# A transformer block with routed experts: 39 blocks for 40, another order around the second norm, and all stacked loads on one queue

**Trace summary.** One profiled execution on the slowest core, in us unless ns is written; L12 is line 12 of the kernel. 1 busy time (PEld: TensorE's weight loads), 2 busy tenths in 40 slices (PEclk: granted clock), 3 DMA queues, 4 the chain that ended last, 5 costly groups with the idle time before them and its releaser, 6 DMA issues.

```text
span 663.2 us, 18308 instructions
## 1 busy us (share of the span) xinstructions
PE 494.5 (75%) x5739; PEld 403.2 (61%) x5770; DVE 465.6 (70%) x1417; ACT 394.2 (59%) x767; POOL 337.6 (51%) x486
## 2 busy tenths in 40 slices
PE   5678887788778787578867675584987988887851
PEld 3467676677667676456756555453785766765631
DVE  5488999988988998778688865746554545554544
ACT  3386777667766775355656533474875656675640
POOL 4144544544354544275688577324046676666642
PEclk9699999988988998798799676685999989999985
DMA  4785345644563556153381114502333333333039
GB/s 137 139 146 120 104 83 98 138 101 84 85 134 86 100 87 135 53 96 86 68 195 42 37 46 140 152 26 69 73 72 70 67 70 71 66 59 76 18 104 278
DMA packets 165166, 63.17 MB, mean 95 GB/s; under 512 B 115011, under 2 KB 157783, under 8 KB 165092
## 3 DMA queue, kind: packets, MB, share of 16 engines
q1 hardware_dynamic: 157792, 53.22, 37.8%
q0 software_dynamic: 4640, 8.48, 4.1%
q10 hardware_dynamic: 2660, 0.53, 0.5%
HBM read 28.40 MB, written 25.38 MB: 81 GB/s over the span
## 4 chain that ended last, share of the span: by engine, by line
PE 38%; DVE 21%; issue 17%; POOL 9%; ACT 6%; DMA 3%; another core or an unknown queue 3%; SPq 2%; DVEq 1%; ACTq 1%; POOLq 0%
PE bank L1367 11%; PE bank L1380 8%; POOL listed L548 3%; DVE p_lo L358 3%; PE bank L1212 3%; DVE O_tok L929 2%; DVE m_bf L944 2%; POOL rstd L537 2%; PE bank L1344 2%; PE bank L1203 2%; ACT h L769 2%; DVE st L836 2%; PE bank L1302 1%; ACT V_hi L755 1%
## 5 line engine op out<-in xcount | busy, mean ns | idle before, releaser
L1033 DVE TENSOR_TENSOR h_lo<-h,h_hi 128x512 f16<-128x512 f32 x112 | 77.2, 691 | 50.2 <-ACT h_hi L772 34.9
L707 ACT ACTIVATE p<-bank 128x512 f32<-128x512 f32 x128 | 76.3, 596 | 57.7 <-POOL p_lo L358 21.0
L769 ACT ACTIVATE h<-bank 128x512 f32<-128x512 f32 x112 | 65.7, 587 | 65.2 <-PE bank L1367 35.0
L944 DVE TENSOR_REDUCE m_bf<-bank 128x4 bf16<-128x512 f32 x128 | 86.8, 679 | 17.4 <-issue 8.5
L1380 PE MATMUL bank<-W_hi,h_hi 128*128 (+1 forms) x448 | 85.2, 223 | 18.5 <-DVE h_lo L1033 14.5
L632 POOL DMA_INDIRECT results<-y_sb,row_info x80 | 86.2, 1078 | 23.0 <-issue 22.2
L1380 PE MATMUL bank<-W_lo,h_hi 128*128 (+1 forms) x448 | 84.5, 223 | 5.8 <-issue 5.8
L1380 PE MATMUL bank<-W_hi,h_lo 128*128 (+1 forms) x448 | 84.4, 223 | 5.0 <-issue 5.0
L548 POOL DMA_INDIRECT listed<-rows_of,row_no x64 | 64.4, 1006 | 41.4 <-DVE row_no L917 25.3
L712 ACT ACTIVATE p_hi<-p 128x512 f16<-128x512 f32 x128 | 80.6, 630 | 5.5
L358 POOL TENSOR_TENSOR p_lo<-p,p_hi 128x512 f16<-128x512 f32 x48 | 56.6, 1180 | 53.0 <-ACT p_hi L712 52.8
(11 more groups left out here) (207 smaller groups left out, 1394.2 us busy)
## 6 DMA issues: line engine op xcount, KB each, us to landing
k_rows<-k_parts SPq DMA_DIRECT2D x32, 256.0 KB, 3.0
Ks<-k_rows SPq DMA_DIRECT2D x64, 128.0 KB
w_in<-in_L_ffn_experts_w SPq DMA_DIRECT2D x16, 256.0 KB
yt<-results SPq DMA_DIRECT2D x16, 256.0 KB, 5.0
ctx_in<-in_ctx SPq DMA_DIRECT2D x15, 256.0 KB
Qs<-q_rows SPq DMA_DIRECT2D x60, 64.0 KB
x_all<-in_x SPq DMA_DIRECT2D x16, 128.0 KB, 3.0
q_rows<-q_parts SPq DMA_DIRECT2D x16, 128.0 KB
```

The lines of the kernel that those rows point to most:

```text
L707: act.activation(p32[:, s % 2, :], T_ps[s % 2][:, :], ACT.Exp, scale=XSCALE).then_inc(exp_done, 1)
L769: act.activation(h32[k % RING][:, :], U_ps[k % RING][:, :], ACT.Silu, scale=1.0 / WSCALE).then_inc(silu_done, 1)
L944: dve.tensor_reduce(m_bf[:, slot, :], M_ps[s % 2][:, :].rearrange("p (n k) -> p n k", k=SK), AX.X, ALU.max).then_inc(max_done, 1)
L1033: dve.tensor_tensor(h_lo[k % RING][:, :], h32[k % RING][:, :], h_hi[k % RING][:, :], ALU.subtract).then_inc(hlo_done, 1)
```

**Starting point.**

- time, median of 3 runs: 666.48 us (665.05 to 666.54)
- profiled execution: 665.02 us, span 663.2 us
- TensorE matmul busy: 494.5 us (75%)
- VectorE busy: 465.6 us (70%)
- ScalarE busy: 394.2 us (59%)
- GpSimd busy: 337.6 us (51%)
- 60 to 400 us (attention): VectorE 288.6 of 340 us, TensorE 261.2, ScalarE 215.3, GpSimd 182.4
- 560 to 600 us (routed blocks): TensorE 32.8 of 40 us, GpSimd 26.3, ScalarE 24.4, VectorE 20.3
- granted TensorE clock, 60 to 400 us: 0.90

**Task.**

```python
x = x + xattn(_layernorm(x), ctx, ctx, ...)   # 16 heads of 8; output normed again, gamma, beta
x = x + attn(_layernorm(x), ...)              # one head of 128, causal
xf = _layernorm(x)
shared = silu(xf @ shared_w1.T) @ shared_w2.T
top_k_gates, top_k_idx = jax.lax.top_k(xf @ gate_w.T, 2)        # softmax over the two
selected = einsum('ted,te->td', einsum('teh,edh->ted', silu(h), experts_w2), gates)
x = x + shared + selected
```

**Modification.** The number of routed blocks becomes 39 in the place of 40 (the worst case, no longer rounded up to a multiple of eight), so the last group of the loops has seven blocks; on GpSimd it stands behind the loop instead of in it. Since 39 is odd, the two accumulators of the shared groups behind the blocks change places. On VectorE the sum for x2 stands in front of the normalisation of x1, in the same slot. On GpSimd `x1b` moves from slot 5 to slot 7, behind that normalisation. The first loads of the stacked queries are issued by SP behind those of the keys, and no longer by ScalarE.

```diff
-BLOCKS = -(-((2 * T + E * (BR - 1)) // BR) // 8) * 8
+BLOCKS = (2 * T + E * (BR - 1)) // BR
 LB = 8
+GROUPS = -(-BLOCKS // LB)
+LAST_LB = BLOCKS - (GROUPS - 1) * LB
...
+        def shared_y(g):
+            return g % 2 if g < BEFORE else (g + BLOCKS) % 2
...
                 stack_keys(sp, r)
-                if h > 0:
-                    if h < 2:
-                        sp.wait_ge(zeroed, h + 1)
-                    sp.wait_ge(q_written, 48 * h + 48)
-                    stack_queries(sp, r, stacked)
+                if h < 2:
+                    sp.wait_ge(zeroed, h + 1)
+                sp.wait_ge(q_written, 48 * h + 48)
+                stack_queries(sp, r)
...
                     if s == 5 and valid(h - 1):
                         root("x1", h - 1)
-                        pool.wait_ge(x1_done, h)
+                    if s == 0 and valid(h - 3):
+                        root("x2", h - 3)
+                    if s == 7 and valid(h - 1):
+                        pool.wait_ge(normed["x1"], (h - 1) * 2 + 2)
                         pool.tensor_tensor(x1b[1 - r][:, :, :], x1[1 - r][:, :, :],
                                            bcast[:, 1:2, :].broadcast_to([P, 2, D]), ALU.add).then_inc(x1b_done, 1)
-                    if s == 0 and valid(h - 3):
-                        root("x2", h - 3)
...
-            scatter(0)
-            with pool.Fori(1, BLOCKS // LB) as i:
-                scatter(i)
+            scatter(0, LB)
+            with pool.Fori(1, GROUPS - 1) as i:
+                scatter(i, LB)
+            scatter(GROUPS - 1, LAST_LB)
...
-                act.wait_ge(zeroed, 1)
-                act.wait_ge(q_written, 48)
-                stack_queries(act, 0, first_queries)
...
-                    if s == 6 and valid(b):
-                        need(dve, mm["x1T"], b)
-                        normalise("x1", b, x1[1 - r], x1n)
...
                             last.then_inc(x2_done, 1)
+                    if s == 6 and valid(b):
+                        need(dve, mm["x1T"], b)
+                        normalise("x1", b, x1[1 - r], x1n)
...
-                            if not isinstance(hm, int) or hm > 0:
-                                pe.wait_ge(stacked, hm * (32 * CB) + 16 * CB)
-                            else:
-                                pe.wait_ge(stacked, 16 * CB)
-                                pe.wait_ge(first_queries, 16 * CB)
+                            pe.wait_ge(stacked, hm * (32 * CB) + 32 * CB)
```

More of the change, by code:

```diff
@@ L277, in perceiver @@
         q_written, k_written, stacked = sem("q_written"), sem("k_written"), sem("stacked")
-        first_queries = sem("first_queries")
         zeroed = sem("zeroed")
@@ L376, in stack_keys, with stack_queries @@
                 eng.dma_start(Ks[r][ROWS_B * b:ROWS_B * (b + 1), :, :], k_from[b]).then_inc(stacked, 16)
-        def stack_queries(eng, r, done):
+        def stack_queries(eng, r):
             q_from = q_rows[r].rearrange("h x i a (b q) -> b (x i a) h q", b=CB)
             for b in range(CB):
-                eng.dma_start(Qs[r][ROWS_B * b:ROWS_B * (b + 1), :, b, :], q_from[b]).then_inc(done, 16)
+                eng.dma_start(Qs[r][ROWS_B * b:ROWS_B * (b + 1), :, b, :], q_from[b]).then_inc(stacked, 16)
+        def shared_y(g):
+            return g % 2 if g < BEFORE else (g + BLOCKS) % 2
         def one(n):
@@ L484, in _, with fetch @@
             sp.wait_ge(listed_done, 16 * 2 * NT)
-            def fetch(i):
-                for b in range(LB):
+            def fetch(i, blocks):
+                for b in range(blocks):
                     need(sp, scattered[b % RING], i * (32 * LB // RING) + 32 * (b // RING - 1))
@@ L494, in fetch @@
                                  ).then_inc(loaded[b], 16)
-            for i in range(BLOCKS // LB):
-                fetch(i)
+            for i in range(GROUPS):
+                fetch(i, LB if i < GROUPS - 1 else LAST_LB)
             for r in range(RING):
-                sp.wait_ge(scattered[r], 32 * (BLOCKS // RING))
+                sp.wait_ge(scattered[r], 32 * len(range(r, BLOCKS, RING)))
             res = results.rearrange("(n t p) d -> p n t d", p=P, n=2)
@@ L623, in _, with scatter @@
                 send_next()
-            def scatter(i):
-                for b in range(LB):
+            def scatter(i, blocks):
+                for b in range(blocks):
                     pool.wait_ge(y_done, i * LB + BEFORE + b + 1)
@@ L772, in unit, with routed @@
                 act.activation(h_hi[k % RING][:, :], h32[k % RING][:, :], ACT.Copy).then_inc(hhi_done, 1)
-            def routed(i, end):
-                for b in range(LB):
+            def routed(i, blocks):
+                for b in range(blocks):
                     for q in range(BU):
@@ L785, in _ @@
                 unit(n, n)
[L786 to L789, removed]
+            routed(0, LB)
+            with act.Fori(1, GROUPS - 1) as i:
+                routed(i, LB)
+            routed(GROUPS - 1, LAST_LB)
             for n in range(N1, NU):
@@ L1048, in shared_out @@
                 tiles = x_all[:, g * GT:g * GT + GT, :]
-                dve.scalar_tensor_tensor(tiles, Y_ps[g % 2][:, :].rearrange("p (t d) -> p t d", d=D), 1.0 / WSCALE, tiles,
+                dve.scalar_tensor_tensor(tiles, Y_ps[shared_y(g)][:, :].rearrange("p (t d) -> p t d", d=D), 1.0 / WSCALE, tiles,
                                          ALU.mult, ALU.add).then_inc(y_done, 1)
@@ L1063, in routed_in, with routed @@
                 dve.tensor_tensor(tiles, tiles, buf[:, 0, :, :], ALU.add).then_inc(routed_added, 1)
-            def routed(i, first, end):
-                for b in range(LB):
+            def routed(i, first, blocks):
+                for b in range(blocks):
                     for q in range(BU):
@@ L1121, in _ @@
             shared_before(EARLY * CH, N0)
[L1122 to L1125, removed]
+            routed(0, True, LB)
+            with dve.Fori(1, GROUPS - 1) as i:
+                routed(i, False, LB)
+            routed(GROUPS - 1, False, LAST_LB)
             adds = {N1 + CH + 1: (0,), N1 + CH + 2: (1, 2), N1 + CH + 3: (3, 4, 5, 6)}
@@ L1130, in _ @@
                 if n == N1 + 1:
-                    block_out(BLOCKS // LB - 1, LB - 1)
+                    block_out(GROUPS - 1, LAST_LB - 1)
                 elif (n - N1) % CH == 1:
@@ L1385, in shared_up @@
             def shared_up(n):
-                g, c = (n // CH) if n < N0 else BEFORE + (n - N1) // CH, n % CH
+                g, c = divmod(n, CH) if n < N0 else divmod(n - N1 + BEFORE * CH, CH)
                 tokens = slice(g * GT * P, (g + 1) * GT * P)
@@ L1391, in shared_down @@
             def shared_down(n):
-                g, c = (n // CH) if n < N0 else BEFORE + (n - N1) // CH, n % CH
+                g, c = divmod(n, CH) if n < N0 else divmod(n - N1 + BEFORE * CH, CH)
                 if c == 0:
                     need(pe, y_done, g - 1 + (BLOCKS if n >= N1 else 0))
-                down(n, n, lambda _: slice(E * HID + c * P, E * HID + c * P + P), Y_ps[g % 2], U_N, c == 0, c == CH - 1)
+                down(n, n, lambda _: slice(E * HID + c * P, E * HID + c * P + P), Y_ps[shared_y(g)], U_N, c == 0, c == CH - 1)
             def weights_of(j):
@@ L1413, in routed @@
             def routed(i, end):
-                for m in range(LB * BU):
+                blocks = LAST_LB if end else LB
+                for m in range(blocks * BU):
                     b, q = (m + AHEAD) // BU, (m + AHEAD) % BU
-                    if q == 0 and not (end and b >= LB):
+                    if q == 0 and not (end and b >= blocks):
                         col[i * LB + b] = weights_of(i * LB + b)
-                    if end and b >= LB:
-                        shared_up(N1 + m + AHEAD - LB * BU)
+                    if end and b >= blocks:
+                        shared_up(N1 + m + AHEAD - blocks * BU)
                     else:
@@ L1455, in _ @@
             shared_before(EARLY * CH, N0)
-            for i in range(BLOCKS // LB):
-                routed(i, i == BLOCKS // LB - 1)
+            for i in range(GROUPS):
+                routed(i, i == GROUPS - 1)
             for n in range(N1, NU):
```

**Estimate beforehand.** The prediction gave three places each its own limit, with VectorE the fullest engine in the attention loop. Start, loop and routed stage summed as 2.5 + 3 + 3.7 = 9.2 us, so 657.3 us, range 649 to 663.

**After the run.** Faster: a run takes 2.2% less time than it did.

| | before | after |
|---|---|---|
| time, median of 10 runs each | 664.72 us (654.56 to 667.96) | 645.48 us (641.86 to 648.21) |
| ratio | | 0.9779 (95% interval 0.9728 to 0.9831) |
| span of the profiled execution | 663.2 us | 637.1 us |
| its mean granted TensorE clock | 0.889 | 0.899 |
| VectorE, TensorE busy | 465.6, 494.5 us | 459.6, 484.3 us |

By the ratio the kernel is faster by 2.2%, which is 14.7 us of 664.7; the two medians lie 19.2 us apart. The interval, 1.7 to 2.7%, leaves no doubt that it is faster, but not that it is so by more than 2%. 9.2 us had been forecast. The ratio is taken over fast executions alone, those within 1.5% of the fastest of their kernel, which leaves out six of the ten before and none after.

A forecast was written before the change was run, and what follows sets the result against it.

The forecast's parts named there:

- The start: Before the first scores: without issuing query loads, ScalarE evacuates pair 1's queries about 3 us earlier; counted as 2.5 us.
- The doubt: At the start: SP issues the queries about 1 us later than ScalarE did, so their landing may take some gain back.
- The attention turns: Attention loop, VectorE fullest: reordering x2 sum and x1b saves 0.2 us net per turn, 15 turns: 3 us.
- The mutual stretching: In each attention turn: VectorE's normalisations into x1n and GpSimd's x1b and p_lo hinder each other; x1n takes 1.86 us.
- The block: Routed stage: the last scatter, the result loads and the end come one block earlier, saving 3.7 us.
- The way to the other side: Stretch moves to xn, GpSimd's wait costs 10.5 us over 15 turns, start gives nothing: 673 us; slower overall had 0.05.

**Why the prediction was right in direction and too small in size.**

By the ratio, 0.9779 of 664.7 us is 650.0 us, just inside the forecast range of 649 to 663; the median measured, 645.5 us, lies below it. 9.2 us were forecast and 14.7 came.

**The main cause.** The largest part of the gain is the new order around the second norm, and within it the place of one GpSimd instruction, x1b (0.73 us). With the new order alone the kernel took 651.3 us, ratio 0.9821, 11.9 us less. With x1b moved behind the normalisations into x1n, and nothing else, the ratio was 0.9881 and 0.9874 on two chips; with VectorE's new order alone it was 0.9961 and 0.9973. That much is shown. How x1b's move pays is not shown in full. It does two things: p_lo, the low part of the probabilities, for which TensorE and then ScalarE wait, no longer stands behind x1b, and x1n ends some 0.4 us earlier. With x1b left in its old place and merely held back until x1n was written, the ratio was 1.0008: x1n was then ready earliest of all (TensorE stood 4.5 us for it in place of 20.1), but p_lo came late (ScalarE stood 48.6 us for it in place of 29.3). So delaying p_lo costs about what an early x1n gives. Which of the two pays in the move, or in what shares, no run separates.

**The start (forecast 2.5 us): right, slightly low.** ScalarE had stood 5.21 us before its evacuation, in part to issue the queries' loads. With only those loads moved to SP the kernel gained 0.56%, 3.7 us; the first scores came 2.8 us earlier. The doubt, that loads issued later would land too late, did not come true: nothing of the gain was lost before the first normalisation of x1.

**The attention turns (forecast 3 us, measured 11.9): this is the term that was mis-sized.** The prediction took 0.2 us net per turn for 15 turns. In turns at full clock that was close: six turns that ran so both before and with the new order alone got 0.31 us shorter each. The mutual stretching was also as read there: beside GpSimd's x1b and p_lo the two normalisations into x1n take 1.86 us, beside p_lo alone 1.44, alone 0.60, and with the whole new order xn grew from 0.58 to 1.05. But its sum priced the stretch, and the stretch is not what pays: with the sum first alone x1n was as short as with x1b's move (1.43 and 1.44 us), for a third of the gain or less. The prediction had in hand that p_lo would start 0.8 us earlier, and gave it no price; nor did it price when x1n ends. In one of the later turns, in which GpSimd also sends the listed rows at about 1 us each, ScalarE sat idle 2.43 us for p_lo before, 2.29 with the sum first alone, 1.48 after and 1.07 with x1b's move alone.

The page "SBUF — State Buffer" of the Trainium skill, section "Who interferes with whom", says that VectorE in a two-port mode and GpSimd exclude each other from a shared pair of ports for a whole instruction. The 0.60, 1.44 and 1.86 us agree that the two hinder each other, but not that it lasts for the whole of each instruction: x1b, p_lo and the x1n pair took 1.99 us from the first start to the last end (230.16 to 232.15 us before), where their lengths undisturbed, 0.73, 1.15 and 0.60, add up to 2.48. The same section says that an instruction outside those modes with at most one input in SBUF does not contend; the sum for x2 takes its other input from PSUM, and it did stay at 0.60 us beside x1b.

**The block (forecast 3.7 us): not settled.** The full change has the ratio 0.9779, the same with 40 blocks 0.9808: 1.9 us, with overlapping intervals. In the traces before and after the blocks take 7.2 us less, 3.8 for the interval that is gone and 0.09 for each of the other 38. Part goes again at the end: from the last block's result to the issue of the result loads it is 5.39 us before and 6.40 after, since the last two results now come 2.3 us apart and GpSimd's two scatters of one block take about 2.7. Against the trace of the change with 40 blocks the blocks take 7.6 us less and the end 1.6 more. Single traces show some 6 us, then, and the repeated runs 1.9.

**The way to the other side (forecast 673 us).** It had GpSimd held back by its new wait for x1n. The wait exists, 4.6 us in 11 turns, but it stands behind p_lo and delays only x1b and xb; the profile shows no instruction that waited for x1b. The same wait in front of p_lo is the kernel with x1b held: its last six turns took 157.4 us, 3.5 more than before.

**What stays open.** Of the reorder's 11.9 us, 2.8 can be placed: nine turns at 0.31 us. There are two candidates for the rest. The first is the six later turns. They took 153.9 us before and 154.7 with the queries' loads alone moved, against 148.3 with the new order alone, 149.9 with x1b's move alone and 147.3 after, all at a granted clock of 0.82 or 0.83. But they took 147.7 us with the sum first alone, which gained 0.3 to 0.4% in all, and 148.7 in the old order with zero products added, both at 0.86 to 0.87. One trace of each does not settle it. The second is the half-clock stretches in the nine turns before them. Two traces with the old order have four each, two traces with the sum first three and two; the five with x1b behind x1n have two, two, one, one and none, and the one with x1b held has one. A turn with one is 0.7 to 1.5 us longer. Zero products in TensorE's wait left one and brought 0.35%. Over all runs the reorder did not change the mean granted clock (0.8983 against 0.8974), which is taken over the whole kernel and does not say in which stage the stretches fall.

**What to carry to other kernels.**

An instruction that nothing urgent waits for may still delay one that is waited for, if it stands ahead of it in its engine's order: look at what is behind it, try the move, and time it by itself. A price read from turns at full clock, here 0.31 us in each of nine, covered only a quarter of what the executions gained. An instruction that is stretched by its neighbour is not yet a cost: removing the whole stretch, at the price of delaying the urgent instruction, brought nothing. And a stage of one trace is weak evidence where the granted clock differs: the later turns looked alike in a kernel that gained 0.4% and in one that gained 1.3%.

**What the runs showed of the hardware.**

Stretching moves with the neighbour. The xn pair takes 0.58 us with little beside it, 0.79 beside xb, 1.05 beside x1b and xb, and 1.67 when p_lo starts before it (x1b held). GpSimd's own instructions hardly grow beside these normalisations (x1b 0.73 to 0.80, p_lo 1.15 to 1.25). They do beside VectorE's own p_lo, which reads two arrays: at 339.66 us before, xb took 1.22 us in place of 0.73, and VectorE's p_lo, beside GpSimd's p_lo and xb, 1.66 in place of 0.68.

TensorE's granted clock fell to its lower level, 1.2 GHz, for stretches of 3.4 us within turns in which the engine never stood idle longer than 1.5 us at a time; a turn with one such stretch was 0.7 to 1.5 us longer than the same turn at 2.4 GHz. Four products of zeros per turn in one of its waits went with a mean granted clock of 0.902 over twelve executions, against 0.894. Executions of one kernel differ in where these stretches fall, which goes with a spread of the times of about 2%: a change of half a per cent can't be read from one trace of each.
